# Adapter stage of a two-part kernel on one core: each weight piece turned one ahead of its split, with two raw and two turned buffers

**Trace summary.** One profiled execution on the slowest core, in us unless ns is written; L12 is line 12 of the kernel. 1 busy time (PEld: TensorE's weight loads), 2 busy tenths in 40 slices (PEclk: granted clock), 3 DMA queues, 4 the chain that ended last, 5 costly groups with the idle time before them and its releaser, 6 DMA issues.

```text
span 1304.5 us, 22327 instructions
## 1 busy us (share of the span) xinstructions
PE 1202.6 (92%) x6284; PEld 1053.3 (81%) x6285; DVE 1027.9 (79%) x715; ACT 297.2 (23%) x302; POOL 178.5 (14%) x101
## 2 busy tenths in 40 slices
PE   1899999999999969899999899999989996999986
PEld 1899999999999958687788787888867885877765
DVE  7687759975875559999889998949499869949960
ACT  2344433333333301111121111121111111111111
POOL 2000000000000011221221212222211221222120
PEclk9999999999999979899999999999998998999988
DMA  7577878998878568766766767666666756757321
GB/s 198 155 235 228 241 232 264 272 282 283 257 243 259 176 164 208 176 169 167 177 159 171 171 162 169 172 158 157 161 153 147 174 136 153 175 135 166 96 73 43
DMA packets 154841, 238.61 MB, mean 183 GB/s; under 512 B 14114, under 2 KB 112546, under 8 KB 154786
## 3 DMA queue, kind: packets, MB, share of 16 engines
q1 hardware_dynamic: 90882, 134.61, 40.6%
q10 hardware_dynamic: 63904, 103.31, 27.3%
HBM read 170.46 MB, written 70.03 MB: 184 GB/s over the span
## 4 chain that ended last, share of the span: by engine, by line
issue 83%; POOL 6%; DVE 5%; PE 3%; DVEq 1%; POOLq 0%; DMA 0%; SPq 0%; ACT 0%
POOL u_split L380 6%; PE prod_ps L1151 3%; DVE wt L867 2%; DVE wt L863 1%; DVEq L984 0%; DVE turned L858 0%; DVEq L965 0%; DVE raw L856 0%; POOLq L382 0%; DMA c_sb<-in_L_cond_C_dram 0%; POOL big L368 0%; DVE exps L596 0%; DVE small L596 0%; DVE plain L958 0%; DVEq L962 0%
## 5 line engine op out<-in xcount | busy, mean ns | idle before, releaser
L1151 PE MATMUL prod_ps<-wt,u_split 128*128 x3312 | 770.9, 395 | 57.8 <-DVE wt L867 41.8
L1151 PEld LDWEIGHTS prod_ps<-wt,u_split 128*128 128x128 f32 x3312 | 631.9, 191 | 196.4 <-issue 64.4
L1076 PE MATMUL prod_ps<-t_split,u_split 128*128 128x400 f32 (+7 forms) x2304 | 376.1, 320 | 1.4 <-ACT t_split L437 1.4
L1076 PEld LDWEIGHTS prod_ps<-t_split,u_split 128*128 128x128 f32 x2304 | 362.9, 190 | 10.7 <-ACT t_split L437 1.5
L380 POOL TENSOR_TENSOR u_split<-plain,u_split 128x1024 fp32r<-128x1024 f32 x69 | 169.3, 2454 | 1077.0 <-ACT u_split L507 1077.0
L858 DVE STREAM_TRANSPOSE turned<-raw 128x2048 f32<-128x2048 f32 x64 | 262.9, 4107 | 2.2
L867 DVE TENSOR_TENSOR wt<-turned,wt 128x2048 f32 (+1 forms) x64 | 232.5, 3632 | 9.2 <-DVE wt L863 8.8
L958 DVE STREAM_TRANSPOSE plain<-xn 128x1024 f32<-128x1024 f32 x69 | 145.7, 2111 | 92.8 <-POOL u_split L380 86.6
L514 ACT COPY res<-prod_ps 128x1024 f32<-128x1024 f32 x69 | 70.1, 1016 | 484.7 <-issue 311.2
L759 DVE TENSOR_TENSOR u_split<-turned_ps,u_split 128x1024 fp32r<-128x1024 f32 x64 | 78.2, 1222 | 56.0 <-ACT u_split L443 55.9
L507 ACT CAST u_split<-plain 128x1024 fp32r<-128x1024 f32 x69 | 72.8, 1055 | 212.7 <-DVE plain L958 212.7
(11 more groups left out here) (159 smaller groups left out, 114.7 us busy)
## 6 DMA issues: line engine op xcount, KB each, us to landing
raw<-in_L_cond_weight_dram SPq DMA_DIRECT2D x256, 256.0 KB, 4.8
xn<-x_dram ACTq DMA_DIRECT2D x138, 256.0 KB, 2.8
out_dram<-res ACTq DMA_DIRECT2D x138, 256.0 KB
x_in<-in_x_dram SPq DMA_DIRECT2D x64, 512.0 KB, 4.8
strip<-kpad_dram SPq DMA_DIRECT2D x64, 512.0 KB, 5.9
x_dram<-x_in ACTq DMA_DIRECT2D x64, 512.0 KB, 5.7
kpad_dram<-kmat SPq DMA_DIRECT2D x3, 64.0 KB, 3.5
kpad_dram<-kmat SPq DMA_DIRECT2D x2, 32.0 KB, 1.8
```

The lines of the kernel that those rows point to most:

```text
L1076: ins = T.matmul(acc[:, lo:hi], u[:, lhs, m, :], t[:, rhs, lo - P * m:hi - P * m], start=(m == 0 and (lhs, rhs) == (0, 0)), stop=(P * m + ...
L1151: ins = T.matmul(prod_ps[:, s, HALF * half:HALF * half + HALF], u_split[s][:, lhs, c, :], wt[:, bass.ds(at_buf + at_w, HALF)], start=(c == ...
```

**Old kernel.**

| what | value |
|---|---|
| time, median of 3 runs | 1307.35 us (1306.9 to 1307.41) |
| profiled execution | 1306.43 us, span 1304.5 us, mean granted TensorE clock 0.975 |
| TensorE busy | 1202.6 us, 92% of the span |
| VectorE busy | 1027.9 us, 79% |
| adapter products (L1151) | 3312 matmuls, 770.9 us busy, 57.8 us idle before them, 41.8 of it ended by VectorE's subtraction L867 |
| L856, 64 times | 34.8 us, mean 544 ns |
| L858, 64 times | 262.9 us, mean 4107 ns |
| L863, 64 times | 76.9 us, mean 1202 ns |
| L867, 64 times | 232.5 us, mean 3632 ns (2250 to 4457) |
| L958, 69 times | 145.7 us, mean 2111 ns |
| stretch 300 to 450 us (filter stage) | TensorE busy 150.0 of 150.0 us, VectorE 100.65 |
| stretch 520 to 600 us (adapter stage) | TensorE busy 71.08 of 80 us, VectorE 78.20, granted clock 0.94 |

**Reference program.**

```python
# the filters K (H x L) come from log_dt, C, log_A_real and A_imag
y = irfft(rfft(x, 2 * L) * rfft(K, 2 * L))[..., :L] + x * D[:, None]
x = x + y * (arange(L)[None, :] < length[:, None])[:, None, :]
w = weight[adapter_ids]                 # (128, 1024, 1024), 16 different ones
x = x + einsum('bsi,boi->bso', x, w)
```

**Modification.** The raw pieces get two buffers instead of four, and the turned ones two instead of one, in the same memory. In a tile of the adapter stage VectorE now turns piece k + 1 first and splits piece k after it, then transposes x as before. In the filter stage all eight pieces of the first two matrices are turned (before: seven) and six of them split; the other two are split ahead of the first tile's transpose (before, of the seventh the cast came ahead of it and the subtraction behind it, and the eighth was turned there and split in the loop). The first adapter's tiles then make no pieces. Loads of raw pieces wait for the turn two pieces earlier. The diff, cut to its core:

```diff
-EARLY = 3
+SLOTS_W = 2
...
-        raw_at = top[0]
-        raw = place("raw", [PIECES, CH, QW], F32)
+        raw = place("raw", [SLOTS_W, CH, QW], F32)
         turned_at = top[0]
-        turned = place("turned", [CH, PO], F32)
+        turned = place("turned", [SLOTS_W, CH, PO], F32)
+        turned_end = top[0]
         u_split = [place(f"u_split{i}", [2, CH, P], F32R) for i in range(BUFS)]
...
-        w_step = sem("w_step")
+        w_fixed = sem("w_fixed")
+        w_high = sem("w_high")
+        second_half_free = sem("second_half_free")
...
-        LAST_PIECE_AT = 24
-        FIRST_MATRIX_AT = (23, 26, 29, 32)
-        SECOND_MATRIX_AT = (42, 46, 50)
-        LATE_LOADS = 30
+        TURN_AT = (23, 27, 31, 35, 39, 43, 47, 51)
+        SPLIT = 6
...
-                for k in range(PIECES - 1):
+                for k in range(SLOTS_W):
                     load_piece(0, k)
...
-                quarters = [(0, PIECES - 1, q) for q in range(4)] + [(1, k, q) for k in range(PIECES) for q in range(4)]
+                loads = {TURN_AT[j - SLOTS_W] + wait: (j, q) for j in range(SLOTS_W, len(TURN_AT) + SLOTS_W)
+                         for wait, q in ((4, 0), (6, 2))}
...
+                    if h in loads:
+                        j, q = loads[h]
+
+                        sp.wait_ge(raw_used, j - SLOTS_W + 1)
+                        load_quarter(j // PIECES, j % PIECES, q)
+                        load_quarter(j // PIECES, j % PIECES, q + 1)
...
+                def load_next(a, k):
+
+                    sp.wait_ge(raw_used, a * PIECES + (k - SLOTS_W + 1))
+                    load_piece(a, k)
 
                 sp.wait_ge(tile_loaded[BUFS - 1], 32)
-                with sp.Fori(2, NA) as a:
-                    for k in range(PIECES):
-
-                        sp.wait_ge(raw_used, (a - 1) * PIECES + k + 1)
-                        load_piece(a, k)
+                with sp.Fori(2, NA - 1) as a:
+                    for k in range(SLOTS_W, PIECES):
+                        load_next(a, k)
+                    for k in range(SLOTS_W):
+                        load_next(a + 1, k)
+                for k in range(SLOTS_W, PIECES):
+                    load_next(NA - 1, k)
...
-                    link(V.tensor_scalar(col[9 + k], col[8 if k < EARLY else 7], float(MAKE * 2 ** k), None, ALU.mult))
+                    link(V.tensor_scalar(col[9 + k], col[8], float(MAKE * 2 ** k), None, ALU.mult))
...
-                rp = raw[:, k, :, :]
-                diag = bass.AP(raw, k * CH * QW, [[PIECES * CH * QW, P], [QW + 32, CH], [1, 32]])
+                slot = k % SLOTS_W
+                rp = raw[:, slot, :, :]
+                diag = bass.AP(raw, slot * CH * QW, [[SLOTS_W * CH * QW, P], [QW + 32, CH], [1, 32]])
...
-                    dve.wait_ge(w_ready, done)
-                    V.scalar_tensor_tensor(diag, eye, quad_mask[:, k:k + 1], diag, ALU.mult, ALU.add).then_inc(w_step, 1)
-                    dve.wait_ge(w_step, done * 2 + 1)
-                    V.transpose(turned[:, :, :].rearrange("p c (o r) -> p o c r", r=32),
+                    if not isinstance(done, int) or done >= SLOTS_W:
+                        dve.wait_ge(w_ready, done - (SLOTS_W - 1))
+                    V.scalar_tensor_tensor(diag, eye, quad_mask[:, k:k + 1], diag, ALU.mult, ALU.add).then_inc(w_fixed, 1)
+                    dve.wait_ge(w_fixed, done + 1)
+                    V.transpose(turned[:, slot, :, :].rearrange("p c (o r) -> p o c r", r=32),
                                 rp.rearrange("p o (r c) -> p o c r", c=CH)).then_inc(raw_used, 1)
 
                 def high():
                     dve.wait_ge(raw_used, done + 1)
-                    V.tensor_copy(hi, turned[:, :, :]).then_inc(w_step, 1)
+                    V.tensor_copy(hi, turned[:, slot, :, :]).then_inc(w_high, 1)
 
                 def low():
-                    dve.wait_ge(w_step, done * 2 + 2)
-                    V.tensor_tensor(lo, turned[:, :, :], hi, ALU.subtract).then_inc(w_ready, 1)
+                    dve.wait_ge(w_high, done + 1)
+                    V.tensor_tensor(lo, turned[:, slot, :, :], hi, ALU.subtract).then_inc(w_ready, 1)
...
-                pieces = {at_h: matrix_piece(0, k, 0, k) for k, at_h in enumerate(FIRST_MATRIX_AT)}
-                pieces |= {at_h: matrix_piece(1, k, 1, PIECES + k) for k, at_h in enumerate(SECOND_MATRIX_AT)}
+                pieces = {at_h: matrix_piece(j // PIECES, j % PIECES, j // PIECES, j) for j, at_h in enumerate(TURN_AT)}
...
-                    if h - 1 in pieces and h - 1 != SECOND_MATRIX_AT[-1]:
+                    if h - 1 in TURN_AT[:SPLIT]:
                         for part in pieces[h - 1][1:]:
                             part()
...
                     for k in range(PIECES):
                         with dve.If(dve.snap(step // (MAKE * 2 ** k) % 2, min_val=0, max_val=1)):
-                            _, high, low = matrix_piece(w + 1, k, (w + 1) % 2, (w + 1) * PIECES + k)
-                            if k == 0:
-
-
-                                dve.wait_ge(half_done, t + FREE)
-                            high()
-                            low()
-                            if k == 0:
-
-                                dve.wait_ge(tile_done, t + FREE)
 
                             if k + 1 < PIECES:
                                 matrix_piece(w + 1, k + 1, 0, (w + 1) * PIECES + k + 1)[0]()
                             else:
                                 with dve.If(dve.snap((w * -1 + 2 * NA - 3) // NA, min_val=0, max_val=1)):
                                     matrix_piece(w + 2, 0, 0, (w + 2) * PIECES)[0]()
+                            _, high, low = matrix_piece(w + 1, k, (w + 1) % 2, (w + 1) * PIECES + k)
+                            if k == 0:
+
+
+                                dve.wait_ge(half_done, t + FREE)
+                            if k == 2:
+                                dve.wait_ge(second_half_free, w)
+                            high()
+                            low()
+                            if k == 0:
+
+                                dve.wait_ge(tile_done, t + FREE)
+                                dve.sem_inc(second_half_free, 1)
 
             def load_step(t):
                 return dve.value_load(table[0:1, bass.ds(t + STEP_AT, 1)], min_val=0, max_val=STEPS)
 
 
-            _, high, low = matrix_piece(1, EARLY - 1, 1, PIECES + EARLY - 1)
-            high()
+            for j in range(SPLIT, len(TURN_AT)):
+                _, high, low = matrix_piece(1, j % PIECES, 1, j)
+                high()
+                low()
             tile_turn(0, 0, 0)
-            low()
             tile_turn(0, 1, 1)
-            matrix_piece(1, EARLY, 1, PIECES + EARLY)[0]()
+            matrix_piece(2, 0, 0, len(TURN_AT))[0]()
             with dve.Fori(0, (SURE - CHUNK) // BUFS) as pair:
```

More of the change, by code:

```diff
@@ L131, in cond_resid_kernel @@
         assert top[0] <= wt1_at + 4 * WHALF
-        top[0] = raw_at + 4 * (PIECES - 1) * CH * QW
+        top[0] = turned_at
         small = place("small", [20, N], F32)
@@ L137, in cond_resid_kernel @@
         power = place("power", [N + 1], I32)
-        assert top[0] <= turned_at
         both = place("both", [4, 2 * N], F32)
@@ L141, in cond_resid_kernel @@
         iota_i = place("iota_i", [L], I32)
-        assert top[0] <= turned_at + 4 * CH * PO
+        assert top[0] <= turned_end
         mask = live[:, :].bitcast(U8)
@@ L241, in load_quarter @@
                 src = matrix[:, PO * k:PO * k + PO, QW * q:QW * q + QW]
-                sp.dma_start(raw[32 * q:32 * q + 32, k, :, :],
+                sp.dma_start(raw[32 * q:32 * q + 32, k % SLOTS_W, :, :],
                              src.rearrange("z (o c) i -> c (z o) i", c=32)).then_inc(raw_loaded[k], 16)
@@ L300, in _ @@
                         load_rows(h + 2)
[L301 to L312, removed]
-                sp.wait_ge(tile_loaded[BUFS - 1], 32)
-                with sp.Fori(2, NA) as a:
-                    for k in range(PIECES):
-                        sp.wait_ge(raw_used, (a - 1) * PIECES + k + 1)
-                        load_piece(a, k)
+                    if h in loads:
[6 more added lines that the diff above has]
+                    load_piece(a, k)
+                sp.wait_ge(tile_loaded[BUFS - 1], 32)
+                with sp.Fori(2, NA - 1) as a:
[5 more added lines that the diff above has]
+                    load_next(NA - 1, k)
         @block.gpsimd
@@ L912, in filter_stage @@
                         filter_low(h + 1)
-                    if h == FIRST_MATRIX_AT[0]:
+                    if h == TURN_AT[0]:
                         for i in range(GROUPS):
```

**Predicted.** TensorE bounds the adapter stage where not starved, VectorE sets four-tile adapters at 12.46 us a tile. Savings 18.8 + 8 + 3.6 less 6 for short adapters give 24 us, so 1283 us, range 1273 to 1299.

**After the run.** Change in run time: -2.7%.

| | before | after |
|---|---|---|
| time, median | 1307.38 us (1306.9 to 1307.67, 4 runs) | 1272.01 us (1271.44 to 1273.92, 4 runs) |
| ratio | | 0.9732, 95% interval 0.9716 to 0.9749 |
| span of the profiled execution | 1304.5 us | 1270.1 us |
| mean granted TensorE clock | 0.975 | 0.982 |
| adapter products, busy / idle before them | 770.9 / 57.8 us | 759.7 / 35.5 us |

What follows compares the result with a forecast made beforehand.

Steps and rivals of the forecast that it cites:

- main mechanism: Adapter stage: turning the next piece before the split hides GpSimd's 2.4 us under a transpose; VectorE's tile falls from 12.46 to about 10.3 us.
- the waits of 18.8 us behind the four-tile adapters and the late first split: TensorE's waits in the adapter stage, 0.65 + 5.64 + 3.21 + 4.76 + 4.53 = 18.8 us, should go.
- the 3.6 us for ScalarE's cast: Adapter stage: TensorE's short waits for ScalarE's cast, 3.6 us, come back as saving.
- 6 us added for the short adapters: Two two-tile adapters and one three-tile: one more turn, 4.6 us, before the last split can't all be hidden; 6 us added.
- The clock's term: TensorE in the adapter stage: each removed wait had also lowered the granted clock, so about 8 us more come back.
- The start and the filter stage: Two splits before the first tile fit its 6.2 us load wait; VectorE's idle time covers the filter stage's additional turn.
- The rival, slower by new collisions: Adapter stage: GpSimd's subtraction falls on the split again, the turn delays eight ends by 4.6 us; about 1344 us, slower 0.07.

**Why the prediction was right in its main mechanism and 11 us short.**

- **Main cause of the 35 us.** Before, VectorE ran behind TensorE, and in that pace GpSimd's subtraction for the tile of x began 0.1 us ahead of the split's subtraction on VectorE, which then took 4.45 us instead of 2.29. VectorE needed 12.46 us a tile with a weight piece, TensorE 10.9, so TensorE waited for the last piece behind four adapters of four tiles (5.64, 3.21, 4.76 and 4.53 us), and behind each of its seven waits of 3.2 to 10.7 us the mean granted clock of the next 6 us was 0.50 to 0.76 (0.50 is 1.2 GHz, 1.00 is 2.4). The change took 22.3 us of TensorE's waits and 11.2 us of its busy time out, most of that slow clock. Cutting GpSimd's subtraction to 8 columns, with the order of before, made the split's subtraction 2.29 us everywhere and the kernel 1260.88 us: that the collision makes it long is shown, though not all of the 48 us that this run saved need be the collision's, as GpSimd's shorter work also lets VectorE transpose x earlier. The sum of the forecast rested on this step, and it held: the waits of 18.8 us behind the four-tile adapters and the late first split, and the 3.6 us for ScalarE's cast, went.

- **The prediction gave the removal to the new order alone; two parts do it, each nearly by itself.** With the order put back and the early start kept, the kernel took 1278.96 us; with the start put back and the new order kept, 1280.87 us. With the old order the collision exists only while VectorE is behind: then ScalarE's cast follows VectorE's transpose of x, and GpSimd lands on the split. In step with TensorE, the cast follows TensorE's end of a tile, and GpSimd lands under the turn. So starting in step is enough to stay in step, for 43 tiles, until a two-tile adapter throws VectorE behind. Delaying VectorE once by 8.3 us at the start, with the old order, cost about 21 us, with three waits of 3.4 to 5.1 us up to some 260 us later. With the new order the same delay cost about 3 us: even behind, VectorE needs 10.2 us a tile, less than TensorE, and comes back. The early start avoids the slow pace; the order does away with it. The second buffers alone were not tried, but the delayed kernel with the old order has them and took 1299.12 us, so they do not remove the waits by themselves.

- **The step that failed: 6 us added for the short adapters, where the runs show 0.1.** The forecast charged the two adapters of two tiles and the one of three with the additional turn ahead of the last split, which they could not hide. Their waits were 8.05, 10.67 and 4.24 us and became 10.55, 10.64 and 1.90: together 23.0 and 23.1. The turn's price was real: with the last split moved ahead of it, the waits fell to 6.12 and 6.27 and the third went, and the kernel took 1260.73 us.

  What the forecast left out is that the collision had lengthened these waits before as well, in two ways. Each two-tile adapter's work held one subtraction that was 2.15 us longer, the three-tile one's two. And at the second and the third VectorE began late: it began its pieces 22.7 us ahead of TensorE's end of the second two-tile adapter (1058.61 to 1081.28), and after the change 26.0 us (1030.31 to 1056.30); at the three-tile one 33.1 and 37.0 us. With GpSimd's subtraction cut to 8 columns, in the old order, the three waits were 6.04 us, 5.96 us and none, so both ways come with GpSimd's long subtraction. At the first adapter VectorE began 26.1 us ahead in both kernels, and the wait grew by 2.5 us. That this is near 4.6 - 2.15 = 2.45 is luck: in the new order an addition of the identity ran into GpSimd's subtraction there (2.49 us instead of 0.48), and a wait of 0.89 us and about as much in gaps of the old order went. The start of VectorE's work for the second adapter, before:

```profile
1058.61 1.23 DVE L863 CAST wt<-turned 128x2048 f32 x1
```

and after, with the long addition at the first adapter ahead of it:

```profile
927.69 2.49 DVE L859 SCALAR_TENSOR_TENSOR raw<-eye,quad_mask,raw 128x256 f32<-128x256 f32 x1
...
1030.31 0.44 DVE L859 SCALAR_TENSOR_TENSOR raw<-eye,quad_mask,raw 128x256 f32<-128x256 f32 x1
```

- **The clock's term was 8 us, and TensorE's busy time fell by 11.2.** The forecast counted what TensorE gets back where no wait lowers its clock any more. Behind the four longer waits that went (5.64, 3.21, 4.76 and 4.53 us) the stretches had held 2.8, 2.1, 2.0 and 2.3 us more than 10.9 us a tile, together 9.1. The forecast put the other stretches at nothing: the one behind the first two-tile adapter, 432 matmuls, took 101.30 us before and 100.18 after, and the first tile 13.08 us before and about 12.6 after. Behind the wait of 0.65 us the granted clock had stayed at 1.00, so not each of the waits had lowered it, as the forecast has it.

- **The start and the filter stage: nothing lost, as forecast.** The two splits moved ahead of the first tile were to fit into the wait for its load, and did: that wait fell from 6.21 to 0.46 us. The first product came 0.9 us earlier, but the filter stage's last products did so, too (453.95 us instead of 454.89), so this is not shown to be the splits' doing. The additional turn in the filter stage cost nothing there: TensorE was busy for 150.0 of 150.0 us between 300 and 450 us, as before, with VectorE at 105.94 instead of 100.65.

- **The rival, slower by new collisions, came half true without cost.** The forecast let GpSimd's subtraction fall under the turn. It does so while VectorE is behind; released by TensorE's pace it meets the split's cast after the change, which rose from a mean of 1202 to 1616 ns. But VectorE had about 0.7 us a tile to spare, and between 520 and 600 us TensorE was busy for 80.00 of 80 us.

The sum of the parts: 18.8 + 3.6 + 11.2 - 0.1 + 0.9 = 34.4 us, the difference of the two spans. Of the 10 us by which it exceeds the forecast's 24.4, 5.9 are the short adapters', 3.2 the clock's and 0.9 the earlier first product's.

**To carry to other kernels.**

Where an engine's instruction is sometimes twice as long, look at what runs on its neighbour at its start, and at what releases the neighbour: if the collision appears only when the engine is late, it keeps the engine late, and one delay is paid in every tile until there is slack. Put an instruction that doesn't collide behind the one that releases the neighbour, and start the stage in step. What stands directly ahead of a hand-over is paid by the shortest round: move work of the next round behind the last hand-over, which took another 11 us off here.

**What the runs showed of the hardware.**

In some pairs GpSimd and VectorE wait for each other by whole instructions here, whichever starts first. From the timeline after the change:

```profile
860.01 2.29 DVE L870 TENSOR_TENSOR wt<-turned,wt 128x2048 f32 x1
860.69 3.86 POOL L381 TENSOR_TENSOR u_split<-plain,u_split 128x1024 fp32r<-128x1024 f32 x1 [8.57 <-ACT u_split L508]
...
882.44 2.39 POOL L381 TENSOR_TENSOR u_split<-plain,u_split 128x1024 fp32r<-128x1024 f32 x1 [7.58 <-ACT u_split L508]
883.53 2.39 DVE L866 CAST wt<-turned 128x2048 f32 x1
...
890.81 4.16 DVE L861 STREAM_TRANSPOSE turned<-raw 128x2048 f32<-128x2048 f32 x1
...
893.25 2.41 POOL L381 TENSOR_TENSOR u_split<-plain,u_split 128x1024 fp32r<-128x1024 f32 x1 [8.41 <-ACT u_split L508]
```

In the first pair VectorE was first and took its 2.29 us, and GpSimd 3.86 instead of 2.39: it ended 2.25 us behind VectorE's end. In the second GpSimd was first and kept its 2.39 us, while the cast, otherwise 1.19 us, took 2.39 and ended 1.09 us behind GpSimd. In the third GpSimd ran under the turn that began at 890.81 us, and neither changed (2.41 and 4.16 us). The Trainium skill, SBUF — State Buffer, section "Who interferes with whom", says that the two engines share a pair of ports, that the one which issues first holds it for the whole instruction, and that a VectorE instruction with one input, outside the modes that use two ports, does not contend. The trace agrees in the three pairs above, for the cast if it ran in such a mode. No row shows the mode; that the cast alone took 1.19 us for as many elements as the subtraction in 2.29 us fits it. What was not expected is that such a collision can choose between two steady paces of a whole stage, 12.46 and 10.9 us a tile, by 8.3 us of delay at its start.
